# Evicting the transposed q on ScalarE instead of VectorE in a fused attention and gate layer

### What does this kernel compute?

```python
x = L0_attn_x
xn = _layernorm(x, axis=-1)
# attention, on windows of 64 tokens
qkv = (xw @ W_qkv).reshape(B * nw, WINDOW, 3, NUM_HEADS, HEAD_DIM)
q = _layernorm(q, ln_gamma, ln_beta)
k = _layernorm(k, ln_gamma, ln_beta)
attn = jnp.einsum('bqhd,bkhd->bhqk', q * SCALE, k)
attn = jax.nn.softmax(attn, axis=-1)
out = jnp.einsum('bhqk,bkhd->bqhd', attn, v).reshape(B * nw, WINDOW, C)
s = out @ W_proj + b_proj
# gate
g = _silu(jnp.einsum('bsi,oi->bso', xn, sign(weight)))
x = x + s * g
```

### Which lines change?

qTe leaves VectorE's list and joins ScalarE's: behind rsk and ahead of silu0 in tiles 1 to 15, behind silu1 and ahead of kTe in tile 0. The two `tensor_scalar` instructions become two `activation` instructions with Identity, with the same operands. The two TensorE steps that waited for VectorE's qTe wait for ScalarE's.

```diff
@@ schedule, VectorE's list
-                   (0, 'qcen'), (0, 'qmul'), (0, 'kmul'), (0, 'qTe')]
+                   (0, 'qcen'), (0, 'qmul'), (0, 'kmul')]
...
-            Vs += [(i, 'kmul'), (i, 'qTe')]
+            Vs += [(i, 'kmul')]
             Vs += [(i - 1, 'sb')]
@@ schedule, ScalarE's list
-                   (0, 'evac4'), (0, 'evac5'), (0, 'silu0'), (0, 'silu1'), (0, 'kTe'),
+                   (0, 'evac4'), (0, 'evac5'), (0, 'silu0'), (0, 'silu1'), (0, 'qTe'), (0, 'kTe'),
...
-            Ss += [(i, 'lnk'), (i, 'rsk'), (i, 'silu0'), (i, 'silu1'), (i, 'kTe')]
+            Ss += [(i, 'lnk'), (i, 'rsk'), (i, 'qTe'), (i, 'silu0'), (i, 'silu1'), (i, 'kTe')]
@@ VectorE
-            def e_qTe(t):
-                vector.wait_ge(ST, T(t, 'qnTq'))
-                vector.wait_ge(SP, 1)
-                vsync(vector.tensor_scalar(
-                    out=qTz[0:64, :].rearrange("p (a b) -> p a b", b=256)[:, :, 0:128],
-                    in0=P_B[0:64, 0:1024].rearrange("p (a b) -> p a b", b=128),
-                    scalar1=gb4[0:64, 0:1], scalar2=gb4[0:64, 1:2], op0=ALU.mult, op1=ALU.add))
-                ev('qTe', t, vector.tensor_scalar(
...
@@ ScalarE
+            def e_qTe(t):
+                scalar.wait_ge(ST, T(t, 'qnTq'))
+                if t == 0:
+                    scalar.wait_ge(SP, 1)
+                scalar.activation(
+                    out=qTz[0:64, :].rearrange("p (a b) -> p a b", b=256)[:, :, 0:128],
+                    in_=P_B[0:64, 0:1024].rearrange("p (a b) -> p a b", b=128),
+                    func=AF.Identity, bias=gb4[0:64, 1:2], scale=gb4[0:64, 0:1])
+                ev('qTe', t, scalar.activation(
+                    out=qTz[64:128, :].rearrange("p (a b) -> p a b", b=256)[:, :, 128:256],
+                    in_=P_B[64:128, 0:1024].rearrange("p (a b) -> p a b", b=128),
+                    func=AF.Identity, bias=gb4[64:128, 1:2], scale=gb4[64:128, 0:1]))
@@ TensorE, in e_scores and in e_PT
-                tensor.wait_ge(SV, V(t, 'qTe'))
+                tensor.wait_ge(SS, S(t, 'qTe'))
```

More of the change, by code:

```diff
@@ L374, in e_kmul @@
                     op=ALU.mult))
-            def e_qTe(t):
-                vector.wait_ge(ST, T(t, 'qnTq'))
-                vector.wait_ge(SP, 1)
-                vsync(vector.tensor_scalar(
-                    out=qTz[0:64, :].rearrange("p (a b) -> p a b", b=256)[:, :, 0:128],
-                    in0=P_B[0:64, 0:1024].rearrange("p (a b) -> p a b", b=128),
-                    scalar1=gb4[0:64, 0:1], scalar2=gb4[0:64, 1:2], op0=ALU.mult, op1=ALU.add))
-                ev('qTe', t, vector.tensor_scalar(
-                    out=qTz[64:128, :].rearrange("p (a b) -> p a b", b=256)[:, :, 128:256],
-                    in0=P_B[64:128, 0:1024].rearrange("p (a b) -> p a b", b=128),
-                    scalar1=gb4[64:128, 0:1], scalar2=gb4[64:128, 1:2], op0=ALU.mult, op1=ALU.add))
             def e_negM(t, h):
@@ L430, in _ @@
                     'qcen': e_qcen, 'qmul': e_qmul, 'kmul': e_kmul,
-                    'qTe': e_qTe, 'rcp': e_rcp, 'normw': e_normw, 'sb': e_sb}
+                    'rcp': e_rcp, 'normw': e_normw, 'sb': e_sb}
             for (t, name) in Vs:
@@ L570, in _ @@
             disp = {'sign': e_sign, 'lnx': e_lnx, 'rstdx': e_rstdx, 'xnTe': e_xnTe,
-                    'kTe': e_kTe, 'lnq': e_lnq, 'rsq': e_rsq, 'lnk': e_lnk, 'rsk': e_rsk, 'PTe': e_PTe,
+                    'qTe': e_qTe, 'kTe': e_kTe, 'lnq': e_lnq, 'rsq': e_rsq, 'lnk': e_lnk, 'rsk': e_rsk, 'PTe': e_PTe,
                     'attnTe': e_attnTe, 'silu0': e_silu0, 'silu1': e_silu1}
```

### Where does the old version spend its time?

How to read it: one execution, slowest core, us unless ns; L and a number is a source line. 1 busy time by engine, 2 the same in 40 slices (tenths; PEclk the granted TensorE clock), 3 DMA queues, 4 the chain that set the end, 5 groups by cost and what they waited for, 6 DMA issues and landing times.

```text
span 477.7 us, 9063 instructions; the slowest of 8 cores (474.4 to 477.7 us)
## 1 busy us (share of the span) xinstructions
PE 359.3 (75%) x3072; PEld 174.0 (36%) x3072; DVE 289.4 (61%) x426; ACT 248.7 (52%) x377; POOL 192.3 (40%) x124
## 2 busy tenths in 40 slices
PE   0025213588989898989898989898989999899641
PEld 0001001244444444444444444444444444444320
DVE  1300892468686767676767676767676767777511
ACT  1000022666666666666666666565656666565620
POOL 5000010223636363645454545363636363636403
PEclk9997757599999999999999999999999999999957
DMA  7999997000202020202020202020201010101001
GB/s 187 269 224 151 166 157 208 4 3 0 89 3 90 0 89 2 89 2 89 2 88 1 91 2 89 1 88 3 89 1 45 2 45 1 46 2 46 6 39 45
DMA packets 13661, 30.51 MB, mean 64 GB/s; under 512 B 1200, under 2 KB 7344, under 8 KB 13616
## 3 DMA queue, kind: packets, MB, share of 16 engines
q0 software_dynamic: 7280, 8.39, 12.4%
q1 hardware_dynamic: 5184, 17.34, 10.4%
q10 hardware_dynamic: 1152, 4.19, 2.8%
HBM read 29.92 MB, written 8.39 MB: 80 GB/s over the span
## 4 chain that ended last, share of the span: by engine, by line
PE 29%; DVE 22%; ACT 16%; issue 12%; DMA 11%; POOL 7%; DVEq 1%; ACTq 1%; POOLq 1%
PE P_A L624 11%; PE P_C L720 10%; DMA wqkv_sb<-wqkv 9%; POOL sq_sb L224 6%; DVE sumsq L322 4%; DVE qkn L370 4%; DVE qkn L359 4%; ACT qk_sb L498 4%; ACT PTz_sb L533 3%; DVE wsum_sb L285 3%; ACT L548 3%; ACT E_sb L548 3%; DVE negM L396 2%; PE P_C L683 2%; PE P_B L671 2%
## 5 line engine op out<-in xcount | busy, mean ns | idle before, releaser
L624 PE MATMUL P_A<-wqkv_sb,xnT 128*128 128x512 bf16 x768 | 182.2, 391 | 42.1 <-DMA wqkv_sb<-wqkv 24.6
L224 POOL TENSOR_TENSOR sq_sb<-qk_sb 128x512 bf16<-128x512 f32 x64 | 71.9, 1124 | 129.0 <-ACT qk_sb L498 80.9
L624 PEld LDWEIGHTS P_A<-wqkv_sb,xnT 128*128 128x128 bf16 x768 | 72.4, 100 | 131.3 <-issue 58.9
L241 POOL TENSOR_TENSOR sg_sb<-s_bf,g_sb 128x1024 bf16<-128x1024 bf16 x16 | 33.9, 2120 | 121.4 <-ACT xnT L487 91.6
L720 PE MATMUL P_C<-wproj_sb,at_sb 128*128 128x512 bf16 x256 | 59.8, 388 | 1.4 <-ACT at_sb L568 1.4
L498 ACT COPY qk_sb<-P_A 128x512 f32<-128x512 f32 x64 | 37.4, 586 | 40.4 <-PE P_A L624 40.0
L230 POOL TENSOR_TENSOR qkc_sb<-qk_sb,m_qk 128x1024 f32<-128x1024 f32 x16 | 46.2, 2886 | 15.9 <-ACT wfs_sb L468 15.9
L653 PE MATMUL P_ST<-wfs_sb,xnT 128*128 128x512 bf16 x128 | 32.1, 396 | 12.8 <-ACT ln L504 12.8
L402 DVE TENSOR_REDUCE S<-E_sb 128x8 f32<-128x512 bf16 x32 | 21.9, 685 | 31.7 <-ACT E_sb L548 31.7
L396 DVE TENSOR_REDUCE negM<-P_C 128x1 f32<-128x512 f32 x32 | 20.6, 686 | 32.8 <-ACT v_sb L500 31.8
L322 DVE TENSOR_REDUCE sumsq<-sq_sb 128x8 f32<-128x512 bf16 x64 | 40.3, 670 | 0.2 <-POOL sq_sb L224 0.2
(11 more groups left out here) (56 smaller groups left out, 448.1 us busy)
## 6 DMA issues: line engine op xcount, KB each, us to landing
x_sb<-x SPq DMA_DIRECT2D x16, 512.0 KB, 4.4
y<-out_sb SPq DMA_DIRECT2D x16, 512.0 KB, 2.9
wqkv_sb<-wqkv POOLq DMA_DIRECT2D x6, 1024.0 KB, 42.3
qkc_sb<-wffnT ACTq DMA_DIRECT2D x8, 512.0 KB, 8.4
wproj_sb<-wproj POOLq DMA_DIRECT2D x1, 2048.0 KB, 68.1
bprojf_sb<-bproj SPq DMA_DIRECT2D x1, 512.0 KB, 15.1
eye_sb<-eye SPq DMA_DIRECT2D x1, 32.0 KB, 10.1
cst_sb<-cst SPq DMA_DIRECT2D x1, 1.0 KB, 7.8
```

Source lines behind the costliest of these rows:

```text
L224: ev(f'sq{g}', t, gpsimd.tensor_tensor(out=sq_sb[:, g * 512:(g + 1) * 512], in0=src, in1=src, op=ALU.mult))
L241: ev('gate2', t, gpsimd.tensor_tensor(out=sg_sb[:, :], in0=s_bf[:, :], in1=g_sb[t % 2][:, :], op=ALU.mult))
L624: ins = tensor.matmul(out=dst, lhsT=xnT[t % 2][:, k * 128:(k + 1) * 128], rhs=wqkv[:, k, n * 512:(n + 1) * 512], start=(k == 0), stop=(k = ...
```

### How fast was the old version?

| | before |
|---|---|
| median of 3 runs | 480.92 us (479.26 to 487.6) |
| profiled execution, its own time | 479.32 us |
| span in the profile, slowest core | 477.7 us (cores 474.4 to 477.7) |
| mean granted TensorE clock by core | 0.936 to 0.966 |
| PE busy | 359.3 us, 75% |
| DVE (VectorE) busy | 289.4 us, 61% |
| ACT (ScalarE) busy | 248.7 us, 52% |
| POOL (GpSimd) busy | 192.3 us, 40% |
| chain that ended last, by engine | PE 29%, DVE 22%, ACT 16%, issue 12%, DMA 11%, POOL 7% |

### What happened to the run time?

Change in run time: +4.9%.

| | before | after |
|---|---|---|
| median | 479.7 us (8 runs, those beside the changed kernel among them) | 503.25 us (8 runs, 502.85 to 504.24) |
| ratio, with its 95% interval | | 1.0493 [1.0479, 1.0506] |
| profiled execution, its own time | 479.32 us | 503.18 us |
| span in the profile, slowest core | 477.7 us (core 7) | 501.5 us (core 2) |
| mean granted TensorE clock by core | 0.936 to 0.966 | 0.931 to 0.961 |

The change made the kernel 4.9% slower. DVE lost 26 us of work and ACT gained 35.

The account below looks back on a forecast made before the run. It took PE's column of projections and scores, fed by ACT, to set each tile's end. About 1.2 us in each of 15 tiles, 18 us, on 480.9 gave near 499; it predicted 498 us, range 489 to 506.

Parts of the forecast that it names:

- What it said bounds the tile: Steady tile: PE's value projections, scores, then row maxima on DVE and exponentials on ACT, with ACT feeding PE, set its end.
- The freed VectorE time is worth nothing: DVE idles 2.12 us before the row maximum, which waits for the scores, so removing two qT evictions there gains nothing.
- The row that the prediction cites for the wait for the scores: Profile row for DVE's row maximum at 286.44, cited as waiting for the scores after 2.12 us idle.
- Two evictions cost 2.0 to 2.4 us: On ACT before SiLU's table load; priced from a plain copy of 1006 ns and the kT eviction of 1.21 us.
- qkv5 would start 0.9 to 1.3 us late, and nothing gives it back: On PE, qkv5 waits for the last SiLU to read its PSUM half; scores, row maxima and exponentials shift as much.
- The backlog of kT, the next xT and the v evictions: Delayed ACT work that may add some tenths of a us by holding up the next tile's qkv0.
- The 1.2 us of the sum: Predicted loss per tile, about 1.2 us, from qkv5's late start and possible tenths from ACT's backlog.
- 1.2 us in each of 15 tiles, 18 us: Whole-kernel sum: about 1.2 us lost in each of 15 tiles, 18 us on 480.9, near 499 us.

### Why was the prediction right, and where it fell short?

The main cause: the two evictions, 1.19 and 1.20 us, stand in ScalarE's list ahead of the second SiLU, whose PSUM half qkv5 overwrites. The SiLU used to end some 1.3 us before qkv5 began (282.54 and about 283.8), of which about 1.05 us could be used: one eviction of 1.21 us made qkv5 0.16 us late. 2.4 us of new work use that up and leave TensorE waiting 1.08 us by the profile in every tile. A steady tile went from 23.47 to 24.71 us, and the kernel from 479.7 to 503.25. It is the place and not the load: with the same two instructions on ScalarE in every tile, but one of them moved into an idle gap earlier in its list, the kernel took 486.66 us.

- *What it said bounds the tile:* value projections on TensorE, then scores, row maxima, exponentials, with ScalarE feeding them. Right. The added 1.24 us lie between the k statistics and the exponentials, and the rest of a tile, 15.40 us, did not change.
- *The freed VectorE time is worth nothing.* Right, and shown: with VectorE made to fill a spare tile for 1.76 us at the same place, the changed kernel took 504.07 us beside 503.25. (The row that the prediction cites for the wait for the scores names ScalarE's v eviction; the kernel's step waits for the scores and for the exponentials of the tile before, and after the change the profile names the scores.)
- *Two evictions cost 2.0 to 2.4 us.* Right, at the upper end: 1.19 and 1.20 us. 64 partitions cost as much here as kT's 128 (1.21 us), with the same 1024 elements in each. The Trainium skill's page "ScalarE: Activation LUTs", section "What ACT_TABLE_LOAD costs", gives 186 ns and 0.833 ns per element, and about 93 ns for each scale or bias that is a column of values: 1.04 us for a plain copy of 1024 elements and 1.23 us with both, by an estimate from that page. The traces have 1.01 us and 1.19 to 1.21 us, and so agree within 3%.
- *qkv5 would start 0.9 to 1.3 us late, and nothing gives it back.* Right: 1.24 us a tile. The backlog of kT, the next xT and the v evictions, which was to add some tenths, added none: the rest of a tile stayed at 15.40 us. The 1.2 us of the sum is so in part luck: the middle of its range for qkv5 was 1.1, the tenths on top did not come, and qkv5 itself was near the upper end.
- *Slack first, cost after.* With one eviction on each engine, and no wait added to the transposition of the softmax weights, the kernel took 484.84 us: the first 1.2 us of work on ScalarE cost 0.16 us a tile, the second 1.08. (Fifteen times 0.16 is 2.4 us; about 2 us more of that kernel's loss are at its start.)
- *The step that failed is the count: "1.2 us in each of 15 tiles, 18 us".* The steady part measured 18.6, and the whole 23.6. Left out was tile 0, a term put at nothing without a reason, where kT comes behind both evictions: TensorE waited 3.12 us in place of 1.27, and the eight matmuls behind it ran at a lower granted clock, 3.18 us in place of 1.89. With tile 0 alone back on VectorE, 3.2 us returned (500.05 us). The 1.8 us still left are not settled; on the core that was followed, 0.8 of them were a slower last projection. The forecast also stood on 480.9 us for the kernel before, whose median over all runs is 479.7: its 18 us would give 497.7.

Busy shares would have pointed the other way, with VectorE at 61% of the span and ScalarE at 52%. The Trainium skill's page "Perfetto Trace Analysis", section "Identifying the Most-Contended Engine", has these engines judged by occupancy and the engine with the highest one optimized first. It does not say to move work away, and TensorE, at 75% here, it judges by other measures. Here VectorE fell by 26 us of work and the time rose by 24: in the stretch that counts VectorE was waiting 2.12 us, and ScalarE had no gap from its table load to kT.

### What carries over to other kernels?

Before work moves to another engine, look for the first consumer behind its new place in that engine's list, and for how long that consumer's result lay ready before it was needed: here work up to that slack was nearly free (0.16 us for the first 1.2), and what went beyond it was paid almost in full in every round (1.08 us for the second 1.2). A buffer that another engine must empty before a matmul may overwrite it is such a consumer, though its data go elsewhere. Count the first round by itself, since its list can be in another order, and here a longer wait in it was also followed by a lower clock of TensorE.

### What was not expected of the hardware?

A start-up wait on TensorE that grew from 1.27 us to between 3.12 and 3.57 us was followed, on all eight cores, by slower matmuls: 3.18 us for eight on core 7, in place of 1.89. There the granted clock was 0.50 of 2.4 GHz, the lower level, from 101 to 104 us, and averaged 0.66 from 100 to 105. Cores of one execution differ in the same way. With one eviction on each engine and no wait added to the transposition of the softmax weights, three cores waited 2.24 to 2.49 us there and then took 2.98 to 3.54 us for the matmuls (one core has seven of the eight on record, in 3.19), and the other five waited 2.04 us and took 1.89 (one has seven, in 1.67). The 1.08 us waits of the steady tiles left the clock as it was (1.00 from 123 to 126 us on core 7): the eight matmuls behind them took 1.89 us.

One more counter to wait for on TensorE, for work that was already done, went with 0.1 to 0.4 us more in the part of the tile that holds it, and taking only that wait away brought the kernel from 487.56 to 484.84 us (1.016 and 1.0089 of the kernel before, each beside its own runs). On the core read, the step with the wait began 0.10 to 0.27 us later behind the matmuls ahead of it; what the engine does in that time no run shows, and the rest of the 0.4 us in some tiles is open.
